# The slot flags of the edge-gated rounds: multiplied in by GpSimd instead of VectorE

**Profile.** One profiled execution on the slowest core, in us unless ns is written; L12 is line 12 of the kernel. 1 busy time (PEld: TensorE's weight loads), 2 busy tenths in 40 slices (PEclk: granted clock), 3 DMA queues, 4 the chain that ended last, 5 costly groups with the idle time before them and its releaser, 6 DMA issues. The chain is left out here.

```text
span 4008.0 us, 129583 instructions
## 1 busy us (share of the span) xinstructions
PE 3517.3 (88%) x53730; PEld 3071.5 (77%) x53730; DVE 2518.5 (63%) x4639; ACT 1442.4 (36%) x1726; POOL 747.1 (19%) x502
## 2 busy tenths in 40 slices
PE   6668998799599799789799569979988997997997
PEld 5657997799499799778788448868876885885886
DVE  5747883564455544456365158867876875886786
ACT  1012222332333333344344135535543543553553
POOL 1846740570175065000000000000000000000000
PEclk9978996899599899889699559979988996996998
DMA  1225540563188366256265636616634652662663
GB/s 55 115 26 152 169 147 18 174 191 115 51 269 269 111 200 189 74 195 214 84 218 179 198 128 209 218 59 220 218 111 169 216 175 99 219 208 74 217 206 112
DMA packets 261646, 628.33 MB, mean 157 GB/s; under 512 B 56991, under 2 KB 92891, under 8 KB 261371
## 3 DMA queue, kind: packets, MB, share of 16 engines
q1 hardware_dynamic: 219064, 545.56, 41.2%
q10 hardware_dynamic: 23232, 66.49, 4.4%
q0 software_dynamic: 19200, 14.12, 1.9%
HBM read 548.57 MB, written 76.99 MB: 156 GB/s over the span
## 5 line engine op out<-in xcount | busy, mean ns | idle before, releaser
L762 ACT CAST dsthot<-hot 128x816 f32<-128x816 bf16 (+3 forms) x550 | 672.2, 1223 | 849.6 <-PE ps L1974 416.4
L771 PEld LDWEIGHTS ps<-parts,codes 125*128 125x128 bf16 x15000 | 620.9, 99 | 233.5 <-issue 155.0
L771 PE MATMUL ps<-parts,codes 125*128 125x64 bf16 (+1 forms) x15000 | 692.8, 205 | 31.8 <-DMA codes<-src_hots 31.7
L785 PE MATMUL ps<-dsthot,msg 128*64 128x136 f32 (+1 forms) x7500 | 701.2, 285 | 7.8 <-ACT dsthot L762 6.8
L785 PEld LDWEIGHTS ps<-dsthot,msg 128*64 128x64 f32 (+1 forms) x7500 | 595.1, 155 | 35.1 <-ACT dsthot L762 7.8
L845 POOL DMA_INDIRECT attr_slots<-attr_in,addr x425 | 542.7, 1277 | 160.4 <-issue 128.3
L771 PE MATMUL ps<-parts,hot 125*128 125x64 bf16 (+1 forms) x13125 | 472.8, 198 | 44.7 <-DVE hot L741 32.3
L771 PEld LDWEIGHTS ps<-parts,hot 125*128 125x128 bf16 x13125 | 452.6, 99 | 68.6 <-DVE hot L741 33.3
L1950 PEld LDWEIGHTS ps<-acc,parts 64*128 64x128 f32 x6250 | 391.2, 192 | 67.9 <-issue 67.9
L1950 PE MATMUL ps<-acc,parts 64*128 64x64 f32 x6250 | 425.8, 280 | 15.6 <-DVE parts L1999 15.3
L1974 PE MATMUL ps<-dsthot,msg 128*64 128x136 f32 x6250 | 431.4, 284 | 2.7 <-DVE msg L2037 2.7
(11 more groups left out here) (283 smaller groups left out, 3673.8 us busy)
## 6 DMA issues: line engine op xcount, KB each, us to landing
hot<-dst_hots SPq DMA_DIRECT2D x200, 442.0 KB
codes<-src_hots SPq DMA_DIRECT2D x200, 416.0 KB
hot<-dst_hots SPq DMA_DIRECT2D x200, 408.0 KB
codes<-src_hots SPq DMA_DIRECT2D x200, 384.0 KB
parts<-attr_slots SPq DMA_DIRECT2D x125, 448.0 KB
codes<-rel_rows SPq DMA_DIRECT2D x50, 800.0 KB
pay<-pay_dram SPq DMA_DIRECT2D x275, 87.5 KB
codes<-src_rows SPq DMA_DIRECT2D x25, 800.0 KB
```

The source lines that it names most:

```text
L762: return nc.scalar.copy(dsthot[:, s, 0:b1 - b0, :], dst16[q][:, b0 * WIN:b1 * WIN].rearrange("p (n w) -> p n w", w=WIN))
L771: m = nc.tensor.matmul(where(b - b0), hot_tile(r, b), table[:, b, k, r * width:(r + 1) * width], start=(r == 0 and k == 0), stop=(r == mas ...
L785: m = nc.tensor.matmul(o, lhs(b - b0), dsthot[:, s, b - b0, :], start=begin, stop=end)
```

**Timings so far.**

- profiled execution, its own time: 4009.67 us
- its span: 4008.0 us
- TensorE busy (matmul): 3517.3 us (88%)
- VectorE busy: 2518.5 us (63%)
- GpSimd busy: 747.1 us (19%), none of it in the edge-gated rounds but for clearing an accumulator between them
- line 2027, VectorE: 500 instructions, 263.5 us, 569 ns mean
- line 2037, VectorE: 500 instructions, 264.0 us, 569 ns mean
- line 1999, VectorE: 250 instructions, 256.4 us, 1026 ns mean; 222.0 us idle before them, until ScalarE's line 1912
- line 644, GpSimd: 25 instructions, 127.5 us, 5134 ns mean, ahead of the rounds

**Task.**

```python
# x: 3125 x 64, edge_attr: 53125 x 32
for l in range(5):
    h = leaky(x @ W1[l] + b1[l]) @ W2[l] + b2[l]                  # per node
    e = leaky(edge_attr @ We1[l] + be1[l]) @ We2[l] + be2[l]      # per edge: the gate
    msg = h[src] * e * dot_scale[l]
    agg = segment_sum(msg, dst, num_segments=3125)
    out = x + agg * res_w[l]
    x = layernorm(out) * ln_g[l] + ln_b[l]
```

**Patch.** The two multiplications by the slot flags go from VectorE to a GpSimd program of the same block. GpSimd waits for the flags of the chunk (`pay_masked`) and for the biased gates of the half (`gate_biased`), multiplies in place, and signals `scaled`, for which VectorE waits ahead of line 2037 as before. Shapes, types, buffers and the order of everything else stay.

```diff
                         ahead, k1 = later(c, (k + 1) // U), (k + 1) % U
                         if not past_end(ahead):
                             leak(ahead, k1)
-                        v.wait_ge(gate_biased, times(c, U, k + 1))
-                        v.wait_ge(pay_masked, times(c, 1, 1))
-                        for j in range(2):
-                            m = nc.vector.tensor_tensor(ms[j], ms[j], row_bc(pay_on[:, q, 4, b0 + j:b1:2], D), op=ALU.mult)
-                        m.then_inc(scaled, 1)
                         if k == 1 and not is_first(c):
 
                             v.wait_ge(summed, times(c, U))
@@
                     next_windows(v)
                     v.wait_ge(acc_added, CH + 1)
+
+                @block.gpsimd
+                def _(pool):
+                    def turn(c, q):
+                        pool.wait_ge(pay_masked, times(c, 1, 1))
+                        for k, (b0, b1) in enumerate(units):
+                            ns = [(b1 - b0 + 1) // 2, (b1 - b0) // 2]
+                            pool.wait_ge(gate_biased, times(c, U, k + 1))
+                            for j in range(2):
+                                m = msg[:, k, j * 7 * D:(j * 7 + ns[j]) * D].rearrange("p (n c) -> p n c", c=D)
+                                s = nc.gpsimd.tensor_tensor(m, m, row_bc(pay_on[:, q, 4, b0 + j:b1:2], D), op=ALU.mult)
+                            s.then_inc(scaled, 1)
+                    sweep(pool, turn)
             rejoin()
```

**Forecast.** The prediction took TensorE, busy 267.06 of 270 us, as the limit: no gain from VectorE's freed 263.5 us, a loss of 16 us over 125 chunks plus about 2 us for drains. Predicted 4041 us, 8 in 10 between 4015 and 4085.

**Outcome.** Change in run time: +0.63%.

After the change the kernel takes 4046.25 us in the median (5 runs, 4039.14 to 4046.95), before it 4017.77 us (5 runs, 4013.68 to 4026.55): a ratio of 1.0063, with a 95% interval from 1.0046 to 1.008. The medians lie 28.5 us apart; by the ratio the change costs some 25 us.

The account below looks back on a forecast made before the run.

Parts of the forecast that it names:

- No gain from the work taken off VectorE: Edge-gated rounds: TensorE is the limit, so removing 263.5 us of multiplications from VectorE gains nothing; faster by over 0.2%: 0.10.
- The two engines block each other when both read two SBUF operands: GpSimd's multiplications against VectorE's line 1999, read from line 605's 3.32 us and GpSimd's 5219 ns median against 3035 ns least.
- its length alone: VectorE's line 605, 2176 elements, undisturbed: some 2.4 us likely, from 569 ns for at most 448 elements.
- The loss was charged to one half of each chunk: Second half of a chunk: GpSimd's second multiplication starts just ahead of the leaky maximum, which then ends 0.4 us late.
- The size, 0.13 us per chunk and 2 us for the drains: Edge-gated rounds: 0.13 us for each of 125 chunks, 16 us, plus about 2 us where five rounds drain.
- three lengths of one multiplication: GpSimd's multiplication of 384 elements: 0.69 us by the least duration, about 0.9 us, or 1.18 us by the median.
- the case that came: Multiplications of about 0.9 us: the second starts just ahead of the maximum, which ends near 3157.2, 0.4 us late.
- the first two cases: One multiplication takes 0.69 us, the maximum being just in time, or about 0.9 us, the maximum ending 0.4 us late.
- the harmful one: One multiplication takes about 0.9 us, so the second starts just ahead of the maximum, which ends 0.4 us late.
- The slack: Second half of a chunk: the leaky maximum ends at 3156.41 and TensorE's gates start at 3156.85, 0.44 us later.
- The way to no slowdown: GpSimd's pair clears before it hurts and TensorE's order stays full: 4021 us; within 0.2% had 0.36.

**Why the prediction was right.**

The main cause, shown: in the second half of each chunk GpSimd's second multiplication is still running when VectorE's leaky maximum wants to start, and VectorE waits for it. The maximum of that half grows from 1093 to 1549 ns in the mean, TensorE's gates start 0.12 to 0.14 us behind the end of the scatter that they followed without a gap before, a chunk takes 0.18 us more, and 125 chunks make some 22 of the 25 us lost (ratio 1.0063). With the second multiplication held back until the maximum was done, and all the same work on GpSimd, the kernel took 4021.53 us against 4017.38 before; with GpSimd filling at those times and reading nothing, 4020.81 us.

The prediction was 4041 us, and 4046.25 were measured. Its range, 4015 to 4085 us, held the time before as well, so what speaks for it is the mechanism, step by step:

- **No gain from the work taken off VectorE: right.** VectorE's busy time fell from 2518.5 to 2356.7 us, and no kernel became faster, not even those without the loss (4021.26 us with the first half's multiplications moved, 4021.53 us with all moved and one held back). TensorE was busy 267.06 of 270 us in a round; what it waited for was the end of one instruction, not VectorE's time as a whole.
- **The two engines block each other when both read two SBUF operands: right that they block; the count of operands is not shown.** It was read from line 605 of the kernel before, which took 3.32 us beside GpSimd's multiplication. The prediction put its length alone at 2.4 us, from 569 ns for at most 448 elements, which gives 2.8 us in proportion; the trace has it at 2.42 us, in the one case in which line 605 began first, so the figure was right and its working was not. The block is now shown by the kernel with one multiplication held back, and that it goes with GpSimd's reading by the one in which GpSimd fills instead of multiplying: there the maximum is back at 1025 ns. The Trainium skill says so in "SBUF — State Buffer", section "Who interferes with whom": "A DVE instruction with two SBUF inputs contends with a GpSimd instruction that reads SBUF", not with one that only writes it. Both halves of that sentence agree with the trace, 1343 ns mean beside multiplications and 1025 ns beside fills. That VectorE's instruction must read two operands does not follow from these runs: one that reads a single operand was held up too (last section).
- **The loss was charged to one half of each chunk: right, with no reason given.** With the first half alone on GpSimd its maximum stayed long, 1138 ns, and the kernel took 4021.26 us; with the second half alone, 4039.56 us. In the first half the maximum meets the end of GpSimd's first multiplication, waits briefly, and still ends 0.37 us ahead of the gates.
- **The size, 0.13 us per chunk and 2 us for the drains: right in kind, low by some 7 of 25 us, and as near as it is in part by luck.** Measured is 0.18 us per chunk, 24 x 5 x 0.18 = 22 us, and 5 x 0.49 = 2.5 us at the ends of the rounds. The prediction named three lengths of one multiplication, 0.69 us (the pair just clears), 0.9 us (it falls into the maximum) and 1.18 us, and took 0.13 us without saying how it weighed them. For the case that came it had the gates 0.4 us late, about twice too much; its own times give 3154.16 + 2 x 0.9 + 1.09 = 3157.05 for the end of the maximum, not 3157.2, and so 0.2 us. It then entered a third of the 0.4 us, and the two errors largely cancel.
- **The length of one multiplication of 384 elements: between the first two cases, near the harmful one.** Measured is 0.84 us. The 0.69 us was in proportion to 1700 elements: 0.84, 0.94 and 3.04 us for 384, 448 and 1700 elements (the last with bf16 inputs) lie on a line of 1.7 ns per element with some 0.2 us besides (an estimate from these three), and the proportion leaves out the 0.2 us. The Trainium skill gives 4497 ns for an fp32 addition of 2048 elements in "GPSIMD Engine Reference", section 3.1; an estimate in proportion is 0.84 us for 384, and the run with the second half alone shows 842 ns.
- **The slack was too large on paper.** Before, the maximum ended 0.44 us ahead of the gates in the second half, and the prediction took all of it as room. After the change the gates start 0.14 us (3191.85 to 3191.99) to 0.25 us (3181.07 to 3181.32) behind its end, and in none of the traces sooner than 0.14 us. So of the 0.44 us at most 0.30 us was slack, and the maximum grew by 0.46 us.
- **The way to no slowdown, that GpSimd's pair clears in time and the kernel stays at 4021 us, did not happen by itself**, but it is where the kernel goes (4021.53 us) when the second multiplication is kept out of the maximum's way.

**What to carry to other kernels.**

Before moving elementwise work to an idle engine, ask which instructions of the other engines will run beside it and whether both sides read SBUF: here the moved instruction cost nothing by itself, and an unedited neighbour on the critical path grew by 42%. Look for the one short wait that the bottleneck engine depends on, and lay the moved work's end before it or its start behind it; one wait did that here and took the loss away. Freed time on an engine that is not the bottleneck was worth nothing here, even 161.8 us of it.

**What the runs showed of the hardware.**

The one that started first ran at full length and the other waited for it. In GpSimd's stage ahead of the rounds VectorE's line 605 once began 0.04 us ahead of GpSimd's multiplication: it took 2.42 us, and the multiplication 5.28 us, against 3.04 us at the least.

```profile
125.47 2.42 DVE L605 TENSOR_TENSOR hot<-h_t,iota 125x2176 f32<-125x2176 f32 x1 [1.20 <-PE ps L657]
125.51 5.28 POOL L644 TENSOR_TENSOR acc<-parts,codes 125x1700 f32<-125x1700 bf16 x1 [3.52 <-PE ps L657]
```

An instruction of VectorE that reads one operand from SBUF can be held up too. Line 609 does, and beside the last multiplication of that stage it took 3.10 us, and the same to 0.01 us in each of the other five traces; it ended 0.24 us behind the multiplication (239.56 + 5.21 = 244.77). Line 558, of the same operation, shape and tile, took 0.38 us while GpSimd was idle. Which one-operand instructions are held up, and why, was not tried.

```profile
106.41 0.38 DVE L558 TENSOR_SCALAR h_t<-h_t 125x425 f32<-125x425 f32 x1
...
239.56 5.21 POOL L644 TENSOR_TENSOR acc<-parts,codes 125x1700 f32<-125x1700 bf16 x1
...
241.91 3.10 DVE L609 TENSOR_SCALAR h_t<-h_t 125x425 f32<-125x425 f32 x1
```

When VectorE arrives during one of two GpSimd instructions that stand back to back, it gets its turn between them. In the first half the maximum arrives during the first multiplication, runs next, and the second multiplication is what grows, to 1519 ns in the mean against 842 ns with the second half alone on GpSimd:

```profile
L2067 POOL TENSOR_TENSOR msg<-msg,pay_on 128x384 f32<-128x384 f32 x125 | 189.9, 1519 | 0.0
```

The wait is not paid in full: there the first multiplication of 0.94 us, begun at 3184.36, still had some 0.32 us to go when the maximum started at 3184.98, and the maximum became only 0.17 us longer. In the second half the pair had 0.55 us to go, and the maximum became 0.40 us longer. The difference is 0.15 us both times, and 0.14 to 0.15 us for all 243 maxima of that execution that began while a multiplication ran. So the maximum waits until the multiplication is done and is not merely slowed, and some 0.15 us of it runs during the wait. Why that part is hidden was not tried.
